# Regions of 292, 512 and 256 columns for the last pair of batches in a modulated-convolution and FFN kernel

## Chip, cores and metric

The kernel runs on the 8 cores of one Trainium2 chip. Each core works on 8 of the 64 batch rows, and no core exchanges anything with another. The metric is the time of one execution in microseconds (us), that of the slowest core. Profile rows are of core 5, the slowest core of the profiled execution.

## What is computed

For each batch row, x (64 channels by 1024 columns, float32) goes through four convolution layers of kernel size 3 whose weights are scaled per batch row by a projection of `cond`. The layers keep the length, double it, keep it and halve it. Their result y (64 x 1024) then goes through an FFN with a residual:

```
x_flat = y.reshape(-1, 1024)
logits = x_flat @ gate_w.T + expert_bias
one_hot = one_hot(argmax(logits), 4)
base_out = y @ W_up.T
z = einsum('nh,erh->ner', x_flat, lora_A)
delta = sum over e of one_hot[e] * (z[:, e] @ lora_B[e].T)
out = x + base_out + delta
```

## The kernel before

The 8 batch rows of a core form 4 pairs, and a pair's two batches of 64 rows fill the 128 partitions. The convolutions run on columns; `turn_y` transposes their result into `YT`, whose 8 blocks of 128 columns are the stationary side of the FFN products. Each operand is split into a high and a low part, and `PASS` takes three of the four products, so one FFN result is summed from 8 x 3 = 24 matmuls.

The moving side is `WT`, 1060 columns wide: 4 gate columns and 32 low-rank columns (`GA` = 36), then the 1024 columns of W_up. `REG` (L77) cuts the 1060 columns into three regions, each summed in a PSUM bank of its own of 512 float32 (`f0B`, `f1B`, `f2B`): 36 + 256, 384 and 384 columns. Region 0 holds the gate and the low-rank columns.

Around the FFN of pair j there are these steps:
- `ffn(j, r, first, end)` (L1329) issues products first to end of region r. Before its first product it waits until the pair before has had its region r added (`added`).
- `route(j)` (L807 to L829, VectorE) picks the expert from region 0 in seven small operations. `turn_z(j)` (L1346, TensorE) transposes what it leaves, and `z_out(j)` (L496, ScalarE) copies this into `zT`.
- `low_rank(j, r)` (L1356) adds one matmul of `zT` with `BT` to the region and signals `f_psum`.
- `add(j, r)` (L839, VectorE) adds the region in PSUM to the rows of x in SBUF and writes `OUT`; it signals `added`.
- SyncE stores. Pairs 0 to 2 are stored whole (L344, 512 KB). The last pair is stored in two parts (L346 to L349): columns 0 to `cut` after the second add, the rest after the third. After that it waits for both `out_stored` semaphores, and the kernel ends.

The order on each engine is written out by hand. TensorE ends with these calls:

```
            ffn(3, 0, 0, 12)
            ffn(3, 0, 12, 24)
            ffn(3, 1, 0, 12)
            turn_z(3)
            ffn(3, 1, 12, 24)
            low_rank(3, 0)
            low_rank(3, 1)
            ffn(3, 2, 0, 12)
            ffn(3, 2, 12, 13)
            ffn(3, 2, 13, 24)
            low_rank(3, 2)
```

VectorE ends with `add(2, 1)`, `add(2, 2)`, `route(3)`, `add(3, 0)`, `add(3, 1)`, `add(3, 2)`. ScalarE ends with `yt_out(3, 1)` and `z_out(3)`.

The split of the weights (`ffn_part`, L295) and their loads go by `REG` as well; `WT` itself is one contiguous tile, so a product may read any run of its columns.

Of the kernel before, what the change touches and what calls it, by code (L numbers as in the profile page):

```python
# [13 lines left out]
P = 128  # L14
# [6 lines left out]
def adaln_ffn_kernel(  # L21
# [35 lines left out]


    B, _, T = x.shape
    D = P  # L60
    ER = E * R
    PAIRS = B // 2
# [7 lines left out]
    GA = E + ER  # L70
# [4 lines left out]
    M = 6  # L75

    REG = [(0, GA + 2 * P), (GA + 2 * P, 3 * P), (GA + 5 * P, 3 * P)]  # L77

    H_FIRST, H_SECOND, Q_TAB, R_TAB, H_SUM, TABLES = 0, 1, 2, 4, 9, 10
    MIDDLE = 2  # L80
# [6 lines left out]
    with ctx:  # L87
# [151 lines left out]
        def upto(i, a):  # L239

            return 2 * i + a + 1
# [8 lines left out]
        def later(i, a):  # L250

            return 2 * i + a - 1
# [21 lines left out]
        def x_cols(i, a):  # L274
            return X[:, i % 2, a, N:3 * N + 2]
# [16 lines left out]
        def h_planes(a):  # L292
            return H[:, a, 0:OD].rearrange("p (g m) -> p g m", g=3)

        def ffn_part(part, r, c0, c1):  # L295
            n0, n = REG[r]
            return WT[:, part, c0:c1, n0:n0 + n]

        def ffn_raw(r, c0, c1):
            half, at, n = c0 // (CH // 2), c0 % (CH // 2), REG[r][1]  # L300
            return raw_slots[2 * r + half][:, at * n:(at + c1 - c0) * n].rearrange("p (c o) -> p c o", o=n)
# [6 lines left out]
        @block.sync  # L308
        def _(sp):
            def load_x(i):  # L310
                sp.dma_start(X[:, i % 2, :, N:3 * N + 2], x_pairs[i]).then_inc(x_landed[i % 2], 16)

            def load_ffn(r, half):
                sp.dma_start(ffn_raw(r, CH // 2 * half, CH // 2 * (half + 1)),
                             (ffn_w0, ffn_w1, ffn_w2)[r][:, CH // 2 * half:CH // 2 * (half + 1), :]
                             ).then_inc(l_ffn[2 * r + half], 16)

            sp.dma_start(mod[:], mods).then_inc(l_mod, 16)
            sp.dma_start(h_tab32, conv_tabs[:, 0:2, :].rearrange("p t o -> p (t o)")).then_inc(l_h_tab, 16)
            sp.dma_start(x_cols(0, 0), x_first[0]).then_inc(x0_landed[0], 16)  # L320
            sp.dma_start(wT[:], conv_in).then_inc(l_conv_in, 16)
            sp.dma_start(x_cols(0, 1), x_first[1]).then_inc(x0_landed[1], 16)
            sp.dma_start(q_tab32, conv_tabs[:, 2:4, :].rearrange("p t o -> p (t o)")).then_inc(l_q_tab, 16)
            sp.dma_start(edge_in[:], conv_edge).then_inc(l_edge, 16)
            sp.dma_start(v_tab[:], conv_tabs[:, 4:7, :]).then_inc(l_v_tab, 16)
            for half in range(2):
                load_ffn(0, half)
            load_x(1)
            for half in range(2):
                load_ffn(1, half)  # L330
            load_ffn(2, 0)
            sp.wait_ge(wt_lo[0], 2)
            load_ffn(2, 1)
            sp.wait_ge(wt_lo[0], 4)
            sp.dma_start(lb_raw, lora_b3).then_inc(l_lora, 16)
            sp.wait_ge(h_psum, upto(0, 1))
            load_x(2)
            sp.wait_ge(wt_lo[1], 4)
            sp.dma_start(XR, x_rows[0]).then_inc(xr_landed, 16)
            sp.wait_ge(xs_lo, later(1, 1))  # L340
            load_x(3)
            for i in range(1, PAIRS):
                sp.wait_ge(added, 3 * i)
                sp.dma_start(out_rows[i - 1], OUT[:, (i - 1) % 2, :]).then_inc(out_stored[(i - 1) % 2], 16)  # L344
                sp.dma_start(XR, x_rows[i]).then_inc(xr_landed, 16)
            cut = REG[2][0] - GA  # L346
            for n, cols in ((2, slice(0, cut)), (3, slice(cut, T))):
                sp.wait_ge(added, (PAIRS - 1) * 3 + n)
                sp.dma_start(out_rows[PAIRS - 1][:, cols], OUT[:, (PAIRS - 1) % 2, cols]).then_inc(out_stored[(PAIRS - 1) % 2], 16)  # L349
            last = (PAIRS - 1) % 2  # L350
            sp.wait_ge(out_stored[last], 16 * ((PAIRS - 1) // 2 + 2))
            sp.wait_ge(out_stored[1 - last], 16 * (PAIRS // 2))
# [34 lines left out]
        def _(act):  # L387
# [110 lines left out]
            def ffn_hi(r, half):  # L498
                act.wait_ge(l_ffn[2 * r + half], 16)
                c0, c1 = CH // 2 * half, CH // 2 * (half + 1)  # L500
                nc.scalar.activation(ffn_part(HI, r, c0, c1), ffn_raw(r, c0, c1), ACT.Copy).then_inc(wt_hi, 1)  # L501
# [184 lines left out]
        def _(dve):  # L686
# [111 lines left out]
            def ffn_lo(r, c0):  # L798
                dve.wait_ge(wt_hi, 2 * r + c0 // (CH // 2) + 1)
                nc.vector.tensor_tensor(ffn_part(LO, r, c0, c0 + 2), ffn_raw(r, c0, c0 + 2),  # L800
                                        ffn_part(HI, r, c0, c0 + 2).bitcast(F32), ALU.subtract).then_inc(wt_lo[r], 1)
# [29 lines left out]
            def add(j, r):  # L831
                dve.wait_ge(f_psum, 3 * j + r + 1)
                if r == 0:
                    dve.wait_ge(xr_landed, 16 * (j + 1))
                    if j >= 2:
                        dve.wait_ge(out_stored[j % 2], 16 * (j // 2))
                n0, n = REG[r]
                lo = max(n0, GA)
                nc.vector.tensor_tensor(OUT[:, j % 2, lo - GA:n0 + n - GA], fB[r][:, lo - n0:n],  # L839
                                        XR[:, lo - GA:n0 + n - GA], ALU.add).then_inc(added, 1)  # L840
# [236 lines left out]
            q_split(2, 1)  # L1077
            scale_t(3, 0)
            add(0, 0)
            yt_out(1, 1)  # L1080
            add(0, 1)
            add(0, 2)
            x_differences(3, 0)
            h_from_psum(2, 0)
# [51 lines left out]
        def _(pe):  # L1136
# [191 lines left out]
            def ffn(j, r, first_product, end):  # L1328
                if first_product == 0:  # L1329
                    if j:  # L1330
                        pe.wait_ge(added, 3 * j - 2 + r)
                    pe.wait_ge(yt_lo, upto(j, 1))
                n0, n = REG[r]
                for k in range(first_product, end):
                    c, (w, m) = k // 3, PASS[k % 3]
                    if j == 0 and k % 6 == 0:
                        pe.wait_ge(wt_hi, 2 * r + k // (FP // 2) + 1)
                        pe.wait_ge(wt_lo[r], k // 6 + 1)
                    mm = pe.matmul(fB[r][:, 0:n], YT[:, j % 2, w, c, :], WT[:, m, c, n0:n0 + n], start=(k == 0), stop=(k == FP - 1))  # L1339
                if r == 0 and end == FP:  # L1340
                    mm.then_inc(z_psum, 1)
# [7 lines left out]
            def low_rank(j, r):  # L1349
                if r == 0:  # L1350
                    if j == 0:
                        pe.wait_ge(bt_ready, 1)
                    pe.wait_ge(zt_ready, j + 1)
                n0, n = REG[r]
                lo = max(n0, GA)
                pe.matmul(fB[r][:, lo - n0:n], zT[:], BT[:, lo - GA:n0 + n - GA], start=False, stop=True,  # L1356
                          skip_group_check=True).then_inc(f_psum, 1)
# [25 lines left out]
            make_r(1)  # L1383
            conv_h(1, 1)
            ffn(0, 0, 0, 6)
            ffn(0, 2, 0, 6)
            ffn(0, 2, 6, 8)
            ffn(0, 2, 8, 12)
            ffn(0, 2, 12, 14)
# [18 lines left out]
            turn_y(1, 1)  # L1408
            conv_h_outer(2, 1)
            low_rank(0, 0)  # L1410
            low_rank(0, 1)
            low_rank(0, 2)
            make_r(2)
            ffn(1, 0, 0, 12)
# [111 lines left out]
```

## Time and profile before

| | us |
|---|---|
| median of 3 runs | 113.01 (112.91 to 113.42) |
| the profiled execution, its own time | 113.38 |
| its span on core 5, first to last instruction | 111.6 |
| spans of the eight cores | 110.2 to 111.6 |

The span starts at 0; the times of rows are counted from there. Durations are taken from the one profiled execution, whose own time of 113.38 us has 1.8 us around its span. TensorE's weight loads have rows of their own (PEld) and run beside its matmuls (PE). The end of a matmul is modelled, so the pace of a run of matmuls is read from the distance between starts.

### The profile page before, as it was taken

The numbers are of one execution on the slowest core, as the hardware profiler recorded it, in microseconds if no ns is written. First come the engines' busy times: TensorE is split into PE (matmuls) and PEld (weight loads), VectorE is DVE, ScalarE is ACT, GpSimd is POOL, SyncE is SP. The second block draws the span as 40 slices with busy tenths as digits, with TensorE's granted clock in tenths as the row PEclk, the third lists the DMA queues.
The fourth block names the chain that finished last, engine by engine and source line by source line (L and its number), as shares of the span: only waits on it lengthen the run. The fifth ranks groups of instructions, "written<-read, shape, count | busy, mean of one in ns | idle before, by whom it ended". The sixth has DMA issues, their size and how long they took to land.

```text
span 111.6 us, 1968 instructions; the slowest of 8 cores (110.2 to 111.6 us)
## 1 busy us (share of the span) xinstructions
PE 106.7 (96%) x715; PEld 101.9 (91%) x715; DVE 81.3 (73%) x190; ACT 60.6 (54%) x113; POOL 3.7 (3%) x26
## 2 busy tenths in 40 slices
PE   6997999999999999999999999999999999999990
PEld 6876789998998999999999999999999999999980
DVE  3138899979769999999999995998997803512301
ACT  5149897989699494689248635596526130200000
POOL 5001000002000000000000000000000000000000
PEclk9999999999999999999999999999999999999999
DMA  3799999978600000280047000000007500084021
GB/s 84 109 267 285 296 308 315 328 189 261 206 9 6 0 0 0 28 349 0 6 151 210 15 0 6 0 0 0 3 0 214 157 10 0 0 225 151 18 106 70
DMA packets 4185, 12.23 MB, mean 110 GB/s; under 512 B 432, under 2 KB 1072, under 8 KB 4176
## 3 DMA queue, kind: packets, MB, share of 16 engines
q1 hardware_dynamic: 4176, 12.10, 36.2%
q8 instruction: 6, 0.10, 0.4%
q14 instruction: 3, 0.02, 0.1%
HBM read 10.00 MB, written 2.10 MB: 108 GB/s over the span
## 4 chain that ended last, share of the span: by engine, by line
PE 86%; DMA 5%; DVE 4%; SPq 1%; issue 1%; DVEq 0%
PE f2B L1339 15%; PE f1B L1339 15%; PE f0B L1339 12%; PE yB L1312 8%; DMA wT<-conv_in 5%; PE qrB L1298 5%; PE tB L1325 3%; PE f1B L1236 3%; PE yB L1236 3%; PE qrB L1286 3%; PE h1B L1312 2%; PE h0B L1312 2%; PE h1B L1207 2%; PE h1B L1273 1%; PE h0B L1273 1%; PE h1B L1257 1%
## 5 line engine op out<-in xcount | busy, mean ns | idle before, releaser
L1339 PE MATMUL f2B<-WT,YT 128*128 128x384 f32 x96 | 18.3, 340 | 0.0
L1339 PE MATMUL f1B<-WT,YT 128*128 128x384 f32 x96 | 17.9, 338 | 0.0
L1339 PEld LDWEIGHTS f1B<-WT,YT 128*128 128x128 f32 x96 | 16.5, 188 | 0.1
L1339 PEld LDWEIGHTS f2B<-WT,YT 128*128 128x128 f32 x96 | 16.4, 188 | 0.1
L1339 PE MATMUL f0B<-WT,YT 128*128 128x292 f32 x96 | 14.0, 298 | 0.0
L1339 PEld LDWEIGHTS f0B<-WT,YT 128*128 128x128 f32 x96 | 13.1, 188 | 0.4 <-issue 0.2
L1312 PE MATMUL yB<-G,RR 128*128 128x256 f32 x72 | 9.6, 282 | 0.0
L1312 PEld LDWEIGHTS yB<-G,RR 128*128 128x128 f32 x72 | 9.0, 189 | 0.0
L491 ACT ACTIVATE YT<-tB 128x512 fp32r<-128x512 f32 x8 | 4.7, 592 | 7.6 <-PE tB L1325 7.6
L789 DVE SCALAR_TENSOR_TENSOR Y<-yB,d_all,mid 128x510 f32<-128x510 f32 x6 | 4.5, 749 | 5.2 <-PE yB L1312 5.2
L450 ACT ACTIVATE G<-H 128x771 fp32r<-128x771 f32 x6 | 5.1, 850 | 3.9 <-DVE H L753 3.9
L795 DVE TENSOR_TENSOR YT<-tB,YT 128x512 fp32r<-128x512 f32 x8 | 5.5, 685 | 2.4 <-ACT YT L491 2.4
L800 DVE TENSOR_TENSOR WT<-stage,WT 128x584 fp32r<-128x584 f32 (+1 forms) x8 | 6.6, 856 | 0.0
L1140 PE MATMUL f2B<-warm 128*128 128x128 f32 x22 | 5.4, 436 | 1.1 <-DVE warm L702 1.1
L496 ACT ACTIVATE zT<-tB 96x128 fp32r<-96x128 f32 x4 | 1.1, 272 | 9.7 <-PE tB L1346 9.5
L1298 PE MATMUL qrB<-Q,stat 128*128 128x256 f32 x45 | 6.1, 287 | 0.0
L1140 PEld LDWEIGHTS f2B<-warm 128*128 128x128 f32 x22 | 4.8, 329 | 1.1 <-DVE warm L702 1.1
L758 DVE TENSOR_TENSOR G<-H,G 128x771 fp32r<-128x771 f32 x6 | 5.7, 953 | 0.0
L782 DVE TENSOR_TENSOR RR<-R,RR 128x768 fp32r<-128x768 f32 x6 | 5.7, 951 | 0.0
L1298 PEld LDWEIGHTS qrB<-Q,stat 128*128 128x128 f32 x45 | 5.5, 189 | 0.1
L403 ACT ACTIVATE XS<-X,s 128x768 fp32r<-128x768 f32 x4 | 3.7, 929 | 3.2 <-DVE X L721 3.2
L501 ACT ACTIVATE WT<-stage 128x1168 fp32r<-128x1168 f32 (+1 forms) x4 | 5.3, 1331 | 0.0
(189 smaller groups left out, 200.7 us busy)
## 6 DMA issues: line engine op xcount, KB each, us to landing
rows<-x SPq DMA_DIRECT2D x4, 512.0 KB, 5.0
X<-x_pairs SPq DMA_DIRECT2D x3, 514.0 KB, 6.9
rows<-ffn_w SPq DMA_DIRECT2D x2, 768.0 KB, 13.9
stage<-ffn_w SPq DMA_DIRECT2D x2, 768.0 KB, 11.1
out<-rows SPq DMA_DIRECT2D x3, 512.0 KB, 3.7
stage<-ffn_w SPq DMA_DIRECT2D x2, 584.0 KB, 9.2
X<-x_first SPq DMA_DIRECT2D x2, 257.0 KB, 5.9
stage<-lora_b SPq DMA_DIRECT2D x1, 384.0 KB, 6.0
```

The lines of the kernel that those rows point to most:

```text
L450: nc.scalar.activation(G[:, a, HI, :, 0:N + 1], h_planes(a), ACT.Copy).then_inc(h_hi, 1)
L491: nc.scalar.activation(YT[:, i % 2, HI, :, C * a:C * a + C], tB[:, :].rearrange("p (c o) -> p c o", o=C), ACT.Copy).then_inc(yt_hi, 1)
L501: nc.scalar.activation(ffn_part(HI, r, c0, c1), ffn_raw(r, c0, c1), ACT.Copy).then_inc(wt_hi, 1)
L758: nc.vector.tensor_tensor(G[:, a, LO, :, 0:N + 1], h_planes(a), G[:, a, HI, :, 0:N + 1].bitcast(F32), ALU.subtract).then_inc(h_lo, 1)
L782: nc.vector.tensor_tensor(RR[:, a, LO, :], R32[:, a, :], RR[:, a, HI, :].bitcast(F32), ALU.subtract).then_inc(r_lo, 1)
L795: nc.vector.tensor_tensor(yt[:, LO, :, :], tB[:, :].rearrange("p (c o) -> p c o", o=C), yt[:, HI, :, :].bitcast(F32), ALU.subtract).then_i ...
L800: nc.vector.tensor_tensor(ffn_part(LO, r, c0, c0 + 2), ffn_raw(r, c0, c0 + 2), ffn_part(HI, r, c0, c0 + 2).bitcast(F32), ALU.subtract).the ...
L1140: pe.matmul(bank[:, 0:P], warm[:], warm[:], start=True, stop=True)
L1236: mm = pe.matmul(y0B[a][:, N * f:N * f + N], R32[:, a, P * (3 - t):P * (4 - t)], h, start=(t == 0), stop=(t == 3))
L1298: mm = pe.matmul(dst[:, :, C * r:C * r + 2 * C], stat[:, w, R_TAB + t, :], Q[:, :, m, :].rearrange("p a (j f c) -> p f a j c", f=2, c=C)[: ...
L1312: mm = pe.matmul(dst, RR[:, a, w, P * taps[t]:P * taps[t] + P], G[:, a, m, g, t:t + N], start=(n == 0 and t == 0), stop=(n == 2 and t == 1))
L1339: mm = pe.matmul(fB[r][:, 0:n], YT[:, j % 2, w, c, :], WT[:, m, c, n0:n0 + n], start=(k == 0), stop=(k == FP - 1))
```

## The change

`REG_LAST` is added, and the last pair's products, low-rank matmuls, adds and the dividing column of its store go by it. Region 0 stays at 292 columns. Region 1 has 512 columns of W_up, where it had 384, and region 2 has 256, where it had 384. The store of the last pair is divided at output column 768, where it was divided at 640. The other pairs, the loads and the split of the weights stay with `REG`.

```diff
+    REG_LAST = [(0, GA + 2 * P), (GA + 2 * P, 4 * P), (GA + 6 * P, 2 * P)]
...
+        def region(j, r):
+            return REG_LAST[r] if j == PAIRS - 1 else REG[r]
...
-            cut = REG[2][0] - GA
+            cut = region(PAIRS - 1, 2)[0] - GA
...
@@ add
-                n0, n = REG[r]
+                n0, n = region(j, r)
...
@@ ffn
-                n0, n = REG[r]
+                n0, n = region(j, r)
...
@@ low_rank
-                n0, n = REG[r]
+                n0, n = region(j, r)
```

## Rows read from the trace of the kernel before

**Rows 1.** The page: span, busy time by engine, granted TensorE clock in 40 slices.
```profile
span 111.6 us, 1968 instructions; the slowest of 8 cores (110.2 to 111.6 us)
...
PE 106.7 (96%) x715; PEld 101.9 (91%) x715; DVE 81.3 (73%) x190; ACT 60.6 (54%) x113; POOL 3.7 (3%) x26
...
PEclk9999999999999999999999999999999999999999
```

**Rows 2.** The chain that ended last, from 95 us: start, us, what.
```profile
96.36 3.38 PE f0B L1339 x24
...
104.33 4.17 PE f2B L1339 x24
...
108.71 0.56 DVE rows L839
```

**Rows 3.** The timeline of the last pair: start, us, engine, line, operation.
```profile
96.53 0.55 DVE L839 TENSOR_TENSOR rows<-f2B,rows 128x384 f32<-128x384 f32 x1
...
99.57 2.24 PE L1339 MATMUL f1B<-WT,YT 128*128 128x384 f32 x12
...
101.13 0.19 DVE L829 TENSOR_TENSOR zm<-zm 128x32 fp32r<-128x32 f32 x1
...
101.65 0.27 PE L1346 MATMUL tB<-ident,zm 128*96 128x128 f32 x1
...
101.96 0.27 ACT L496 ACTIVATE zT<-tB 96x128 fp32r<-96x128 f32 x1 [6.54 <-PE tB L1346]
...
103.87 0.28 PE L1356 MATMUL f0B<-BT,zT 96*128 96x256 f32 x1
...
103.99 0.34 PE L1356 MATMUL f1B<-BT,zT 96*128 96x384 f32 x1
...
104.16 4.33 PE L1339 MATMUL f2B<-WT,YT 128*128 128x384 f32 x24
104.19 0.42 DVE L839 TENSOR_TENSOR rows<-f0B,rows 128x256 f32<-128x256 f32 x1 [2.87 <-PE f0B L1356]
104.53 0.55 DVE L839 TENSOR_TENSOR rows<-f1B,rows 128x384 f32<-128x384 f32 x1
105.11 4.53 SPq L349 DMA_DIRECT2D out<-rows  x2
...
108.33 0.34 PE L1356 MATMUL f2B<-BT,zT 96*128 96x384 f32 x1
108.71 0.56 DVE L839 TENSOR_TENSOR rows<-f2B,rows 128x384 f32<-128x384 f32 x1 [3.63 <-PE f2B L1356]
```

**Rows 4.** SyncE's waits from 108 us: total, times, longest.
```profile
SPq L87 <- DMA out<-rows: 1.5, 1, 1.5
```

**Rows 5.** DMA issues from 104 us: size, us from issue to landing.
```profile
out<-rows SPq DMA_DIRECT2D x1, 320.0 KB, 2.2
out<-rows SPq DMA_DIRECT2D x1, 192.0 KB, 1.9
```

**Rows 6.** DMA in short stretches: stretch, us, busy times, PEclk, DMA share, GB/s.
```profile
106.80:107.00 0.20, 0.20 (x3) 0.20 (x2) 0.00 (x0) 0.00 (x0) 0.00 (x0) 1.00 0.12 39
...
110.00:110.20 0.20, 0.00 (x0) 0.00 (x0) 0.00 (x0) 0.00 (x0) 0.00 (x0) 1.00 0.28 108
```

**Rows 7.** Line 839 over the whole span: ns min/median/max of each form.
```profile
L839 DVE TENSOR_TENSOR rows<-f0B,rows x4: 415/416/425, 54.7 to 104.2; 128x256 f32<-128x256 f32 x4
...
L839 DVE TENSOR_TENSOR rows<-f2B,rows x4: 548/552/558, 56.1 to 108.7; 128x384 f32<-128x384 f32 x4
```

**Rows 8.** TensorE's timeline earlier, for the distance between starts.
```profile
78.83 3.40 PE L1339 MATMUL f0B<-WT,YT 128*128 128x292 f32 x24
82.07 0.88 PE L1312 MATMUL h0B<-G,RR 128*128 128x256 f32 x6
82.79 1.60 PE L1312 MATMUL yB<-G,RR 128*128 128x256 f32 x12
84.23 1.57 PE L1339 MATMUL f2B<-WT,YT 128*128 128x384 f32 x8
```

**Rows 9.** Weight loads of those 12 matmuls of 256 columns: ns min/median/max.
```profile
L1312 PEld LDWEIGHTS yB<-G,RR x12: 187/189/193, 82.7 to 84.0; 128*128 128x128 f32 x12
```

## Prediction, made before the change was run

> **What bounds the kernel now.** I read the page first. TensorE is busy for 106.7 of 111.6 us, and its granted clock is full in every slice [rows 1], so a matmul column costs 1/2.4 GHz = 0.417 ns throughout. VectorE and ScalarE have slack on average, but an average says nothing about the end of the kernel, so I went on to the chain of waits [rows 2]. From 96.36 us it is TensorE alone: region 0, region 1, region 2 of the last pair, without a gap. Behind the last matmul stands one VectorE operation, the add of region 2, from 108.71 to 109.27 us. The span ends at 111.6 us, so 2.3 us more go by after that add. The waits of SyncE say on what: 1.5 us for the landing of the last store, behind the store's own issue [rows 4]. The tail is thus made of three things in a row that nothing covers: last low-rank matmul, last add, last store. Everything before them is the stream of TensorE.
>
> So a change of the regions can act in two ways: it can alter the length of TensorE's stream, and it can alter what hangs behind it. The number of columns and of matmuls is the same before and after: 24 x (384 + 384) against 24 x (512 + 256).
>
> **Step 1: the 48 products of regions 1 and 2.** I need the distance between starts for each width. For 384 columns: 24 products start at 104.16 and the matmul behind them at 108.33, so 4.17 us / 24 = 173.8 ns [rows 3]; the chain has the same 4.17 us [rows 2]. For 256 columns the nearest are the convolution's 12 matmuls, 82.79 to 84.23: 1.44 / 12 = 120.0 ns. For 292 columns: 78.83 to 82.07, 3.24 / 24 = 135.0 ns [rows 8]. At 0.417 ns a column these are 160.0, 106.7 and 121.7 ns, and 13.8, 13.3 and 13.3 ns on top: a cost per matmul that doesn't depend on the width. No matmul of 512 columns of this kind is in the trace. On the line through those rows it takes 213.3 + 13.6 = 226.9 ns. The lower bound is 213.3 ns, the columns alone; the upper bound is two matmuls of 256, 240 ns. I take the line, because three widths lie on it. Region 1 then grows by 24 x (226.9 - 173.8) = 1.27 us and region 2 shrinks by 24 x (173.8 - 120.0) = 1.29 us: together -0.02 us. By the bounds it is 24 x (333.3 - 347.6) = -0.34 to 24 x (360 - 347.6) = +0.30 us.
>
> **Step 2: the low-rank matmuls.** The one of region 1 grows by 128 columns, +0.05 us ahead of region 2. The last one shrinks: from its start to the start of the add it was 108.33 to 108.71, 0.38 us with 384 columns; the one of 256 columns has 103.87 to 104.19, 0.32 us [rows 3]. So -0.06 us, and -0.01 us for both.
>
> **Step 3: the adds.** The last one goes from 384 columns (median 552 ns) to 256 (416 ns) [rows 7]: -0.14 us, all of it on the path. The add of region 1 goes to 512 columns, about 552 + 136 = 0.69 us. It runs beside the products of region 2, which now take 24 x 120 = 2.9 us. VectorE was idle for 3.63 us ahead of the last add [rows 3]; the shorter region takes 1.29 us of it, the longer add 0.14 us, and 2.2 us are left. So that growth costs nothing.
>
> **Step 4: the last store.** It goes from 192 KB to 128 KB, 1.0 KB per partition in place of 1.5. From issue to landing the store of 320 KB took 2.2 us and that of 192 KB 1.9 us [rows 5]: 0.3 us for 128 KB, so about -0.15 us for 64 KB. The bounds are 0 (the landing is all latency, and the difference of those two rows is chance) and -0.30 us (the 64 KB are worth as much as the whole difference). I take the middle value, since the slope is the only one that comes from stores of this same kind. The Trainium skill speaks against such a cut ("DMA: Bandwidth & Descriptors", Measured and Rules for kernel authors: make transfers large, as small ones are mostly fixed cost). The two landings agree that a smaller store has the worse rate, 101 KB per us against 145. By the page's fit, about 2.0 us plus the bytes at 436 GB/s, 64 KB less would still be an estimated 0.15 us less, and the sum would stay the same.
>
> **Step 5: the first store.** It grows from 320 to 384 KB and is issued later: 1.27 us for region 1, 0.05 us for its low-rank matmul and 0.14 us for its add. The issue at 105.11 [rows 3] moves to about 106.57 us. Its data had all moved by 107.0 us [rows 6], 1.9 us after the issue; with 64 KB more at the slope above it is through by about 108.6 us. The data of the last store began to move in the stretch from 110.0 us [rows 6] and will begin at about 109.8. There are 1.2 us between, so the two don't meet. Both are on SyncE's queue, where nothing else is left: the wait for the third add stands behind the first issue, which is done some 2 us before it is needed.
>
> **Step 6: waits that move.** Region 1 of the last pair may start when pair 2's region 1 is added, region 2 when pair 2's region 2 is. The later of these adds ends at 97.08 us, 2.5 us ahead of region 1 [rows 3]. The route chain ended at 101.32 and the transpose behind the first 12 products started at 101.65 [rows 3]; these 12 now last 0.64 us longer, so the transpose waits for nothing. zT was ready at 102.23 for a matmul at 103.87, and this distance grows too. No new wait.
>
> **The sum:** -0.02 - 0.01 - 0.14 - 0.15 = -0.32 us. The profiled execution took 113.38 us, 0.37 above the median of the runs, and would come to 113.06; the same difference against the median of 113.01 gives 112.69, so 112.7 us.
>
> A measurement of this kernel can tell a change from none at about 0.5%, that is 0.57 us. The forecast is a real but small gain inside that.
>
> **Rival A, the gain is swallowed.** The 512-column matmul costs as its upper bound (+0.30 us), or the store's landing does not depend on 64 KB. With only one of them the sum is -0.02 or -0.17 us, about 112.9 us. For it: no row has such a matmul, and the runs shown differ by 0.5 us. Against it: the straight line through three widths. Chance 0.11.
>
> **Rival B, the wide matmul saves.** If the 13.6 ns are hidden under 512 columns, step 1 gives -0.34 us and the sum is -0.64: 112.4 us. For it: it is the one width not seen. Against it: 384 columns hide nothing that 256 don't. With the upper half of what the store may give, this is the case of a gain over 0.5%. Chance 0.13.
>
> **Rival C, slower: region 2 is paced by its weight loads.** A weight load has 189 ns in the trace [rows 9], longer than the 120 ns of a 256-column matmul. If each load could run only beside one matmul, region 2 would go at 189 ns: 24 x 69 = +1.66 us, and the sum +1.34, 114.35 us. It decides from the pace at which the gain is eaten, 120 + 320 / 24 = 133 ns. Against it: those very rows have 189 ns loads and yet a start every 120 ns, over 12 matmuls in a row, so loads overlap. What is new is 24 in a row, from another operand. Chance 0.03. The Trainium skill ("TensorE: Matmul & The Clock Gate", LDWEIGHTS) prices a load by its columns over 1.2 GHz, an estimated 107 ns for 128 columns. The trace's rows are longer than that, as they hold latency; by the page's figure the load fits under 120 ns with 13 to spare, and rival C would not occur.
>
> **Rival D, slower: the two stores meet.** If the first store, now with other cores' stores beside it, took twice as long from issue to its last data, 2 x 2.05 us, it would last until 110.7 and hold up the last one by up to 0.9 us: sum +0.58, 113.6 us. It decides from 1.2 us of lateness, plus the gain. Against it: step 5, and that the store before had those neighbours too. Chance 0.03.
>
> That the change doesn't do what it says I rule out: products, low-rank matmul, add and cut all go by the same table, and no bank is overrun, as 512 float32 are all of one.
>
> **How the numbers follow.** Forecast 0.70, A 0.11, B 0.13, C 0.03, D 0.03. Of the forecast's own share 0.04 lies beyond -0.57 us, where a store worth 0.30 us and half of B's saving come together. Faster by over 0.5%: 0.13 + 0.04 = 0.17. Slower: C and D, 0.06. Within 0.5%: 0.77. The range goes from the sum of the lower bounds, -0.34 - 0.01 - 0.14 - 0.30 = -0.79, to that of the upper ones, +0.30 - 0.01 - 0.14 = +0.15; both at once are rare, so I leave off a tenth below, and take a little above for the scatter of a median: 112.3 to 113.2 us. C and D are left out.
>
> **What would show it.** After the change: region 2's 24 products over 2.9 us and region 1's over 5.4 us, together as before within 0.05 us; a last add of 416 ns; a last store of 128 KB that lands in about 1.75 us; the time from the start of the last low-rank matmul to the end of the span 0.35 us shorter. It is wrong if the 48 products take over 0.1 us more or less than before, if the landing stays at 1.9 us, or if TensorE has a gap ahead of the transpose or of region 2.

## The result and the profile after

The changed kernel took 115.31 us (median of four executions, 115.13 to 115.33), the kernel before 113.22 us beside it (112.91 to 113.63). The ratio is 1.018, with an interval of 1.014 to 1.022: slower, clear of 1, where a small gain inside 0.5% was forecast, and outside the range. In all four executions one or two cores showed a mean granted TensorE clock of 0.97 or 0.985, while in the profiled execution of the kernel before none was under 0.997. Six executions of the runs below, in which at least three cores of one die were under 0.93, are left out of every count.

The first view is that of the cores of the profiled execution, which took 115.31 us: span, and mean granted clock.

```profile
core 0: 111.4 us, clock 1.000
core 1: 113.4 us, clock 0.970
core 2: 110.8 us, clock 0.999
core 3: 110.5 us, clock 1.000
...
core 5: 110.0 us, clock 1.000
```

Seven cores are at 109.9 to 111.4 us, where the eight of the kernel before were at 110.2 to 111.6. One stands alone at 113.4 us. The page of this core has the answer in its row of slices:

```profile
span 113.4 us, 1968 instructions; the slowest of 8 cores (109.9 to 113.4 us)
...
PEclk9999557999999999999999999999999999999999
```

The row of [rows 1] is full in each slice; here the slices from 11 to 20 us are not. The next view is the table of stretches of core 1 (stretch, us, busy time of each engine, PEclk, DMA share, GB/s):

```profile
4.60:8.20 3.60, 3.60 (x35) 2.81 (x33) 0.96 (x4) 1.62 (x4) 0.00 (x0) 1.00 0.80 210
8.20:10.00 1.80, 0.07 (x1) 0.00 (x0) 1.69 (x7) 1.52 (x5) 0.00 (x0) 1.00 1.02 217
10.00:11.40 1.40, 1.36 (x8) 1.28 (x9) 0.92 (x5) 1.38 (x5) 0.38 (x1) 1.00 1.00 367
11.40:18.20 6.80, 6.80 (x22) 5.34 (x21) 3.78 (x18) 4.66 (x11) 0.00 (x0) 0.50 0.98 324
18.20:24.00 5.80, 5.80 (x43) 5.52 (x42) 5.39 (x19) 4.10 (x9) 0.00 (x0) 1.00 0.61 212
```

And this is core 1's timeline of TensorE, where the idle time ends:

```profile
10.04 0.62 PE L1167 MATMUL f0B<-s_sq,w_sum 128*128 128x16 f32 x4 [1.77 <-DVE s_sq L903]
10.50 2.88 PE L1211 MATMUL h1B<-X,h_tab 128*128 128x256 f32 x8
```

TensorE stood idle for 1.77 us ahead of the demodulation matmuls (`demod`), worked for 1.4 us at the full clock, and from 11.4 to 18.2 us its clock was at 0.50, the lower of its two levels, 1.2 GHz. It was busy in all of that stretch, at half its speed. From `demod` to the first product of the last pair core 1 took 98.39 - 10.04 = 88.35 us and core 3 took 95.40 - 9.94 = 85.46: the fall cost 2.9 us, over 80 us ahead of anything that the edit touches. What `demod` waits for follows the load of the convolution weights (wait rows of core 1 from 4 to 12 us: engine, line, releaser, total, times, longest):

```profile
DVE w_sq L912 <- DMA wT<-conv_in: 1.9, 1, 1.9
ACT V1T L397 <- DMA wT<-conv_in: 1.8, 1, 1.8
PE f0B L1167 <- DVE s_sq L903: 1.8, 1, 1.8
```

The last stage is read on a core whose clock held, core 3. Its chain (start, us, what):

```profile
95.47 3.38 PE f0B L1343 x24
98.85 2.77 PE f1B L1343 x12
...
104.63 0.24 PE f1B L1360
104.87 2.85 PE f2B L1343 x24
```

Its timeline:

```profile
105.72 2.95 SPq L353 DMA_DIRECT2D out<-rows  x2
...
107.55 0.28 PE L1360 MATMUL f2B<-BT,zT 96*128 96x256 f32 x1
107.87 0.42 DVE L843 TENSOR_TENSOR rows<-f2B,rows 128x256 f32<-128x256 f32 x1 [2.18 <-PE f2B L1360]
```

The issue and landing of its two stores:

```profile
out<-rows SPq DMA_DIRECT2D x1, 384.0 KB, 2.4
out<-rows SPq DMA_DIRECT2D x1, 128.0 KB, 1.7
```

Region 2 takes 2.85 us where it took 4.17 [rows 2]; the last matmul starts 0.32 us ahead of the add, where it was 0.38, the add takes 0.42 us for 0.56 [rows 3], and the store lands in 1.7 us for 1.9 [rows 5]. From the first product of the last pair to the end of the span, the median of the eight cores is 15.07 us after and 15.28 before. The stage did get faster, by 0.21 us. The fallen clock on core 1, over 80 us earlier, decided the time.

### The profile page after: what moved, and what is told of

It is laid out like the page before. It is cut to its first block, busy times and chain, and to the rows that moved or that the text cites. A ratio compares the mean times of both kernels' runs of the same rounds, so it can differ in the third digit from the quotient of the medians.

```text
span 113.4 us, 1968 instructions; the slowest of 8 cores (109.9 to 113.4 us)
## 1 busy us (share of the span) xinstructions
PE 108.0 (95%) x715; PEld 102.2 (90%) x715; DVE 81.4 (72%) x190; ACT 60.8 (54%) x113; POOL 3.8 (3%) x26
## 4 chain that ended last, share of the span: by engine, by line
PE 89%; DMA 5%; DVE 2%; SPq 1%; issue 0%
PE f1B L1343 16%; PE f2B L1343 14%; PE f0B L1343 12%; PE yB L1316 8%; DMA wT<-conv_in 5%; PE qrB L1302 5%; PE tB L1329 3%; PE f1B L1240 3%; PE yB L1240 3%; PE qrB L1290 3%; PE h1B L1211 2%; PE h1B L1316 2%; PE h0B L1316 2%; PE qrB L1219 1%; PE tB L1175 1%; PE h0B L1277 1%
## 5 line engine op out<-in xcount | busy, mean ns | idle before, releaser
L1343 PE MATMUL f1B<-WT,YT 128*128 128x384 f32 (+1 forms) x96 | 19.2, 352 | 0.0
L1343 PE MATMUL f2B<-WT,YT 128*128 128x384 f32 (+1 forms) x96 | 17.0, 325 | 0.0
L1343 PEld LDWEIGHTS f2B<-WT,YT 128*128 128x128 f32 x96 | 15.3, 188 | 0.0
L1144 PE MATMUL f2B<-warm 128*128 128x128 f32 x22 | 4.5, 374 | 1.1 <-DVE warm L706 1.1
L484 ACT ACTIVATE mid<-h0B,y_fix,d_all 128x512 f32<-128x512 f32 x3 | 2.3, 781 | 5.3 <-PE h0B L1316 5.3
```

## The experiments

**Theory A:** TensorE's clock falls on some core behind the wait ahead of `demod()` in either program; the four executions on record happened all to have such a core; the last pair gains 0.2 us. **Theory B:** the edit brings the fall. The instructions ahead of the last pair are the same in both programs, but their timing need not be. In what follows an execution is called fallen when some core's mean granted clock is under 0.99. Eight executions, of all programs alike, had one core 1.6 to 3.7 us behind the median core without a low clock; what delayed it is not known, and they count as held (not fallen). The kernels ran in four groups, each group on one chip and beside executions of the kernel before.

### Both programs again, and filler in the wait

```diff
             first_h(0, 1)
+            keep_busy(6)
             demod()
```

The first two are the two kernels unchanged; the other two have this edit, which puts six of the warm-up matmuls of the start into the wait.

> The kernel before once more, word for word, to see every core's clock in each execution. Theory A (the slowdown is a fall of TensorE's clock to half on one core, early, behind the wait ahead of the demodulation matmuls, and the edit of the last pair does not cause it): some of the executions have a core with mean granted clock 0.97 or 0.985 and a time near 115 us; the others 113.0. Theory B (the edit causes the fall): all of them at 112.9 to 113.6 us, with every core's clock at 0.99 or more.

> The changed kernel once more, word for word. Theory A: executions with no core below 0.99 come up too, and these take 112.7 us; those with a fallen core 115.3. Theory B: each one has a fallen core and takes 115.1 to 115.4 us.

> The kernel before, with six more warm-up matmuls (12 records, about 1.3 us at the full clock) between first_h(0, 1) and demod(), where TensorE waited 0.6 to 1.8 us. If the wait is what the clock falls after, no core falls below 0.99. Where a core's wait was shorter than 1.3 us the demodulation comes up to 0.7 us later: 113.0 to 113.7 us under either theory.

> The changed kernel with the same six matmuls. Theory A and B, as far as both blame the wait: no fallen core, and a time 0.3 us below that of the kernel before with the six matmuls, 112.7 to 113.4 us. If the fall comes from something else than this wait (the stage at the end, the loads), one core still falls in most executions and the time stays near 115.3 us.

| kernel | executions | fallen | median of the others, us |
|---|---|---|---|
| before, beside the four | 35 | 7 | 113.25 |
| before, copy | 12 | 3 | 113.40 |
| changed | 12 | 5 | 113.05 |
| before, 6 fillers | 11 | 1 | 113.61 |
| changed, 6 fillers | 12 | 0 | 113.50 |

The fallen ones took 114.8 to 119.8 us. Theory B in its strict form is gone: the kernel before falls too, and the changed one has seven executions that hold. With the fallen ones aside the changed kernel's time is the lower one, but not clear of noise (ratio 0.9985, interval 0.9954 to 1.0015), and its 113.05 us is 0.35 above the 112.7 expected. With the fillers 1 execution in 23 was fallen, where none was expected, against 15 in 59 without. They cost about 0.4 us, as six are longer than most cores' waits; the changed kernel with them took 113.50 us, above the 112.7 to 113.4 expected.

### The wait made longer, the wait made shorter

The kernel before with its load of the convolution weights two transfers later, and, in the next group and on another chip, the same with twelve fillers (the long line is cut):

```diff
-            sp.dma_start(wT[:], conv_in).then_inc(l_conv_in, 16)
             sp.dma_start(x_cols(0, 1), x_first[1]).then_inc(x0_landed[1], 16)
             sp.dma_start(q_tab32, ...).then_inc(l_q_tab, 16)
+            sp.dma_start(wT[:], conv_in).then_inc(l_conv_in, 16)
```

> The kernel before with the load of the convolution weights moved behind two more loads, so that the same wait gets longer, by 0.5 to 1.5 us. Theory A: nearly every execution has a fallen core, often several, and takes 115.5 us or more; those without one 113.5 to 114.5. If the wait isn't the cause: falls in 2 or 3 of 10 executions as in the kernel before, and a time up by the delay alone.

> The kernel before with its convolution weights loaded two transfers later, as in the run of 119.43 us whose cores fell on 5 of 8 cores, and with twelve warm-up matmuls (2.56 us) in the longer wait. If the clock falls because TensorE stands idle, no core falls and the time is 114.3 to 115.3 us: the delay of the load alone. If it falls because of the loads' order itself, the cores fall as in that run and the time stays over 118 us.

Without the fillers all of its four counted executions were fallen, at 119.1 to 119.7 us, on five to eight cores each. The kernel before beside it had 11 of 23 fallen, on one or two cores each. The view is that of the cores of the profiled execution:

```profile
core 0: 115.5 us, clock 0.970
core 1: 114.1 us, clock 0.998
core 2: 117.3 us, clock 0.956
core 3: 116.9 us, clock 0.956
core 4: 115.7 us, clock 0.970
core 5: 115.8 us, clock 0.970
core 6: 112.7 us, clock 1.000
core 7: 113.2 us, clock 1.000
```

TensorE's timeline on core 2 has the longer wait:

```profile
12.55 1.03 PE L1163 MATMUL f0B<-s_sq,w_sum 128*128 128x16 f32 x4 [2.77 <-DVE s_sq L899]
```

The five had waited 2.3 to 3.5 us. Cores 6 and 7 had waited 2.0 and 2.7 and did not fall: the wait makes a fall likely, not certain. With twelve fillers the timeline of core 2 shows this:

```profile
8.65 2.84 PE L1140 MATMUL f2B<-warm 128*128 128x128 f32 x24
11.36 0.62 PE L1163 MATMUL f0B<-s_sq,w_sum 128*128 128x16 f32 x4
```

None of its four executions was fallen, and the time is 115.11 us (ratio to the kernel before 1.016, interval 1.013 to 1.019). Against the 113.32 us of the kernel before on that chip (its executions that held) the late load alone costs 1.8 us; the falls that it brought, on the other chip, some 4 us more. The loads are the same in both; what differs is what TensorE does meanwhile, and the chip. The chip alone is no likely reason: 26 of 32 cores fell without the fillers and none of 32 with them, while the unedited kernel before had fallen executions on both chips (11 of 23 and 6 of 29). So it is TensorE's idleness, and not the order of the loads, that the clock falls after. The Trainium skill has such a case ("TensorE: Matmul & The Clock Gate", Loop structure matters more than you think): a wait for a DMA between matmuls in which the clock goes to half. Core 2 above agrees: its clock was at 0.50 from 11.64 us, late in its wait, to 21.8.

The changed kernel with the sums that `demod` waits for ahead of the seeds and blurs (each call has a line of its own in the kernel; here they are put side by side):

```diff
@@ ScalarE
-            seed_v1(); square_w(); seed_v3(); copy_sums(); fill_r_table(0); q_table_hi(); seed_v1n(); root()
+            square_w(); seed_v1(); copy_sums(); seed_v3(); q_table_hi(); root(); fill_r_table(0); seed_v1n()
@@ VectorE
-            square_w(); blur_v1(); sum_w(); sum_s(); square_s()
+            square_w(); sum_w(); sum_s(); square_s(); blur_v1()
```

> The changed kernel with a shorter wait ahead of demod(): the squares and their sum, which it waits for, are computed ahead of the seeds and blurs of the convolution weights on ScalarE and VectorE. Same work, other order. Theory A (the clock falls behind that wait): the wait shrinks by 0.4 to 0.6 us, executions with a fallen core become rarer than the 5 in 12 of the changed kernel, and those without one take 112.4 to 113.0 us. If the falls have nothing to do with the wait, they stay at about 4 in 10.

Its cores waited at most 0.66 us in the profiled execution. Of 11 executions one was fallen, of the 23 of the kernel before beside it 11. The others took 113.53 us, against 113.65, where 112.4 to 113.0 was expected. So a second way to shorten the idleness acts like the fillers; the reordering itself brought no speed that shows (0.9974, 0.9935 to 1.0012).

### How many fillers, and does the edit raise the chance?

Three and four fillers in the changed kernel (0.64 and 0.85 us), and three in the kernel before; the changed kernel three times more and the kernel before once more.

> The changed kernel a third time, to count its executions with a fallen core against those of the kernel before on the same chip. Theory A: the share is that of the kernel before within what some ten executions can tell (3 to 6 of 10), and the executions without one differ by -0.2 us in the median (the stage at the end measured -0.21 us). Theory B: nearly all have one, against a minority before.

> The changed kernel with three warm-up matmuls (0.64 us at the full clock) ahead of demod() in place of six. The wait was 0.6 to 1.8 us, so they delay nothing: executions without a fallen core take what the changed kernel's take, within 0.1 us, 0.3 less than with six. They leave 0 to 1.2 us of the wait, so falls become rarer than without them, though not as rare as with six.

> The same with four (0.85 us): at most 0.2 us of delay on cores with the shortest wait; falls in none or 1 of 10 executions; median over all executions 0.1 to 1.5 us under that of the changed kernel, depending on how often it falls on this chip, and under that of the kernel before.

> The changed kernel, counted once more. So far 9 of its 24 repeated executions had a fallen core, against 16 of 76 of the kernel before on the same two chips. Theory A (the same chance for both programs): this count and that of the next run together lie near the share of the kernel before on this chip, which pools to a difference of under 10 points. Theory B in its weak form (the edit raises the chance): both stay above the kernel before by 15 points or more.

> As the run before it, to double the count. Without a fallen core both take 0.2 us less than the kernel before in the median.

> The kernel before under the same conditions as the two copies of the changed one. Theory A: a share of fallen executions like theirs. Weak theory B: at least 15 points fewer.

> The kernel before with three warm-up matmuls ahead of demod(), the partner of the changed kernel with three. If the wait ahead of demod() is behind the falls in this program as in the other, they come in 0 to 2 of some 12 executions; without them 113.2 to 113.4 us, as the kernel before, and 0.2 above the changed kernel with the same three (113.18 us in its run).

| kernel | executions | fallen | median of the others, us |
|---|---|---|---|
| before, third group | 29 | 6 | 113.32 |
| changed, third group | 12 | 4 | 113.13 |
| changed, 3 fillers | 12 | 0 | 113.18 |
| changed, 4 fillers | 12 | 1 | 113.21 |
| before, fourth group | 35 | 6 | 113.19 |
| changed, fourth group | 11 | 3 | 112.89 |
| changed, fourth group | 12 | 2 | 113.12 |
| before, copy, fourth group | 12 | 4 | 113.18 |
| before, 3 fillers | 12 | 1 | 113.48 |

In the three groups in which both ran unedited, the kernel before had 26 fallen executions of 123 (21%) and the changed one 14 of 47 (30%). A gap of 9 points or more would come by chance about one time in seven. In the second group the changed kernel was not run as it is, and the kernel before fell in 11 of 23; but two variants of the changed one ran there whose edits, too, touch only the last pair (they follow below), and they fell in 10 of 16. With these it is 24 of 63 (38%) against 37 of 146 (25%): 13 points, by chance about one time in eleven. Theory A was given under 10 points and the weak form of theory B, that the edit raises the chance, 15 or more; so the counts decide for neither. That all four executions on record fell would come, at a chance of 0.3 each, about one time in a hundred; why they came together stays open, and so does whether the edit raises the chance of a fall. What is shown is that the kernel before falls as well, and that a fall is what the 2 us are. The changed kernel with fillers had 1 of 36 against 14 of 47 without.

Without the fallen ones, over the same three groups, the kernel before has a median of 113.22 us (97 executions) and the changed one of 113.05 us (33): -0.17 us, by resampling -0.33 to -0.08. The ratios of the four runs of the changed kernel are 0.9985, 0.9976, 0.9982 and 0.9992, and their intervals, which all take in 1, lie between 0.9949 and 1.0015. So the gain shows only when the runs are put together.

The kernel before with three fillers has a fall that they can't reach. In its profiled execution TensorE's row of core 5 shows an earlier wait, for x; the clock fell at its end, at 8.8 us, ahead of the fillers:

```profile
9.09 2.04 PE L1207 MATMUL h0B<-X,h_tab 128*128 128x256 f32 x4 [2.93 <-DMA X<-x_first]
```

Its 113.48 us without the fallen one also missed: 113.2 to 113.4 was expected.

### The parts of the stage at the end

The changed kernel with its store divided at 640:

```diff
-            cut = region(PAIRS - 1, 2)[0] - GA
+            cut = REG[2][0] - GA
```

> The changed kernel with the last store divided at column 640 again, so that the store behind the last add has 192 KB where it had 128; regions and adds stay at 512 and 256. If the store's share of the gain is 0.15 us as predicted, the distance from the start of the last add to the end of the span is 2.75 us (median of the eight cores; 2.60 after the change, 2.86 before). If the landing doesn't depend on 64 KB it stays at 2.60, and if the store is the whole gain it is 2.86.

The median from the start of the last add to the end is 2.75 us, as the first case had it: the store's 64 KB are worth 0.15 us. The landings are those of [rows 5] again, 2.2 and 1.9 us. (Of its ten executions six were fallen, 115.41 us in the median; that tells nothing of the store.)

The changed kernel with regions of 420, 512 and 128 columns:

```diff
-    REG_LAST = [(0, GA + 2 * P), (GA + 2 * P, 4 * P), (GA + 6 * P, 2 * P)]
+    REG_LAST = [(0, GA + 3 * P), (GA + 3 * P, 4 * P), (GA + 7 * P, P)]
```

> The changed kernel with 420, 512 and 128 columns in the last pair, its store divided at 896. Tests whether weight loads pace narrow matmuls (rival C). If the line of 13.4 ns plus 0.417 ns per column goes on, the 24 products of the last region take 24 x 66.7 = 1.6 us, TensorE's stream is as long as before, and the last add starts as early; the tail behind it shrinks by another 0.13 + 0.15 us, 112.7 us in executions without a fallen clock. If weight loads set a floor, the 24 take 24 x 107 = 2.6 us or more (up to 4.5 at 189 ns), and the time rises to 113.7 us or more.

The chain of its core 3, in which `f0B` now has 420 columns and `f2B` 128:

```profile
95.95 4.77 PE f0B L1343 x24
100.72 2.77 PE f1B L1343 x12
...
106.78 2.63 PE f2B L1343 x24
109.41 0.13 PE f2B L1360
109.53 0.02 issue
109.56 0.29 DVE rows L843
```

The 24 products of 128 columns take 2.63 us, 109.6 ns each, where the line has 66.7. Rival C's floor exists, and it lies at 110 ns: under the 119 ns of 256 columns, and far under the 189 ns that a weight load lasts in the trace. Rows from the start of the changed kernel, on core 3, bear on what sets it:

```profile
8.03 0.64 PE L1158 MATMUL f0B<-mod 128*64 128x8 f32 x16
8.60 1.13 PE L1211 MATMUL h0B<-X,h_tab 128*128 128x256 f32 x4
9.94 0.62 PE L1167 MATMUL f0B<-s_sq,w_sum 128*128 128x16 f32 x4 [0.20 <-DVE s_sq L903]
10.40 1.97 PE L1211 MATMUL h1B<-X,h_tab 128*128 128x256 f32 x8
```

The four of `demod` have 16 moving columns and weights of 128 columns (`128*128`), and take 0.46 us, 115 ns each: as long as with 128 moving columns. The 16 of L1158 have weights of 64 columns, and take 0.57 us, 36 ns each. So the floor is no fixed cost per matmul and does not follow the moving columns. The rows fit a pace set by the columns of the weights; no run varied these alone. The Trainium skill prices a weight load by its columns over 1.2 GHz, an estimated 107 ns for 128 ("TensorE: Matmul & The Clock Gate", LDWEIGHTS). The 109.6 ns agree with that. The two executions that held took 114.5 us, as the case of a floor had it: TensorE's stream grew by 1.2 us, and the shorter tail gave 0.3 back.

## Why the prediction was wrong

**The step that failed** stands ahead of step 1: that the granted clock "is full in every slice [rows 1], so a matmul column costs 1/2.4 GHz = 0.417 ns throughout". That was read from one profiled execution of one program. In the changed kernel's, core 1 ran from 11.4 to 18.2 us at 0.50, after 1.77 us of idleness ahead of `demod`; this cost it 2.9 us, and the time is the slowest core's: 115.31 us where 112.7 was forecast. The kernel before had such a core in 37 of 146 executions. No rival held that, although the trace of before had the waits; this is its core 3:

```profile
10.36 0.62 PE L1163 MATMUL f0B<-s_sq,w_sum 128*128 128x16 f32 x4 [1.31 <-DVE s_sq L899]
```

None of the rivals is what happened: C and D placed a loss at the end of the kernel, and no wait or gap arose there. Why all four executions of the changed kernel fell, while the four beside them took no more than 113.63 us, is not known.

**Steps 1 and 2** were a little off. The 12 matmuls of 512 columns take 2.77 us, 230.8 ns each for 226.9 on the line (17.5 ns on top of their columns' 213.3, where narrower ones have 13.3 to 13.8), and those of 256 columns 2.85 / 24 = 118.8 ns for 120.0. With the low-rank matmul, the stream from the first product to the last matmul's start grew from 96.29 to 108.33 (12.04 us) to 95.40 to 107.55 (12.15): +0.11 us where +0.03 was expected. The cost per matmul is thus not quite independent of the width. Rivals A and B both needed more than this. (Rival A's sum with the upper bound alone is 0.00 and not -0.02 us, as the bound stands in place of step 1's -0.02.)

**Step 2's** shorter gap to the add (-0.06), **step 3** (-0.14 for the add) and **step 4** (-0.15 for the store) came as predicted: -0.06, -0.13 and -0.14 in medians of eight cores, and the store alone was confirmed by the run divided at 640. The first store was issued at 105.72 on core 3, 1.8 us before the last matmul, and met nothing (**step 5**), and the transpose waited for nothing (**step 6**).

**The sum** for the stage is -0.21 us where it was -0.32, and executions whose clock held show -0.17 (-0.33 to -0.08). The direction and mechanism at the end held; the size was one third smaller, because of the 512-column matmuls. All of it is small beside a fall that cost 2.9 us on one core.

## What to carry to other kernels

One profiled execution with a full clock says nothing of the others. With eight cores the time is the worst core's, and a wait of TensorE that depends on early loads is a gamble eight times over: look at every core's wait in that place, and at the clocks of every timed execution, before a difference of 2% is put down to an edit. If the instructions ahead of the loss are the same in both programs, time the unchanged kernel again first. Filler matmuls that fit inside the wait make falls rarer (3 fallen of 59 with three to six of them), but a gain in the median is not shown: with three (0.64 us) the changed kernel had 113.18 us over all 12 executions, where without them it had 113.37 and the kernel before 113.34 beside it; the kernel before with three had 113.50, against 113.22. A smaller last region has a shorter add and store, and that helps only while its matmuls are wide enough to cover the pace of their weight loads: 256 columns were, 128 were not.

## What the runs showed that was not expected

**Landings come in two sizes.** In nine profiled executions with a last store of 128 KB, 20 of 72 cores needed 2.35 to 2.52 us from the end of the last add to the end of the span, where the rest needed 2.15 to 2.26. It was always both cores of a pair (0 and 1, 2 and 3, and so on). The profiled execution of the changed kernel in the third group shows both sizes. The landing on core 6:

```profile
out<-rows SPq DMA_DIRECT2D x1, 128.0 KB, 2.1
```

And on core 5:

```profile
out<-rows SPq DMA_DIRECT2D x1, 128.0 KB, 1.7
```

In that execution the stage from the first product of the last pair to the end took 15.33 us in the median, where it took 15.28 before the change: where the slowest core has the longer landing, the gain is gone. The cause is not known; that it takes both cores of a pair may point to something that they share.

**Matmuls with weights of 128 columns have a floor of 110 ns**, though the weight loads last 189 ns in the trace: loads overlap one another, and their duration is not their pace.
